# Cross-attention and a quantised FFN on one core: w1's tiles are turned by transposing transfers

## What was changed

The use "T" is gone from the ring, with its table, the four turns on TensorE and ScalarE's placing. In their place SP waits for the widening of a tile and issues four transfers with `transpose=True`, one for each block of 128x128, from `w1_b` straight to `w1T`. The next widening, and the FFN at its start, wait for the count of these transfers. A group's first tile is issued at the end of SP's part of the batch, behind the loads of x and the context; the three others stand ahead of the first three stores of x1 in the next batch.

```diff
-    w1_turn_at = w1_table(15, UN + 1, UN + 3, UN + 5)
...
-                + ([("T", w1_turn_at[b, u])] if (b, u) in w1_turn_at else []))
...
+            def turn_w1(n):
+
+                if 0 <= n < FT:
+                    sp.wait_ge(w1_bf16, n + 1)
+                    for k in range(KT):
+                        sp.dma_start(w1T[:, k, n * P:(n + 1) * P], w1_b[:, k * P:(k + 1) * P], transpose=True
+                                     ).then_inc(w1_over, 16)
+
             def batch(b, first, last):
...
                     for t in range(TT):
+                        if t < 3:
+
+                            turn_w1(4 * (b - 1 - W1_FROM) + 1 + t)
                         store_x1(b - 1, t)
...
                     load_x(b + 2)
                     load_c(b + 2)
+                turn_w1(4 * (b - W1_FROM))
...
-                elif kind == "T":
-                    pe.wait_ge(w1_bf16, i + 1)
-                    for k in range(KT):
-                        tr = pe.transpose(bank.bitcast(BF16)[:, cut(k)], w1_b[:, cut(k)], ident_b[:, :])
-                    tr.then_inc(w1_turned, 1)
...
-            pe.wait_ge(w1_placed, FT)
+            pe.wait_ge(w1_over, 16 * KT * FT)
...
                 if n > 0:
-                    act.wait_ge(w1_turned, n)
+                    act.wait_ge(w1_over, 16 * KT * n)
                 act.copy(w1_b[:, :], w1_8[:, :]).then_inc(w1_bf16, 1)
-
-            def w1_place(n, bank):
-                act.wait_ge(w1_turned, n + 1)
-                act.copy(w1T[:, :, n * P:(n + 1) * P],
-                         bank.bitcast(BF16)[:, 0:4 * P].rearrange("p (k n) -> p k n", k=4)).then_inc(w1_placed, 1)
...
-                        if use[0] == "T":
-                            w1_place(use[1], work_bank[ring_place(b, use)])
```

More of the change, by code:

```diff
@@ L117, in build @@
     w1_widen_at = w1_table(14, UN, UN + 2, UN + 4)
-    w1_turn_at = w1_table(15, UN + 1, UN + 3, UN + 5)
     def main_uses(b, u):
         return ((fill_first if b == 0 else fill_back).get(u, []) + (fill_last if b == B - 1 else fill if b > 0 or u > 0 else {}).get(u, [])
-                + ([] if b == B - 1 else fill_next.get(u, []))
-                + ([("T", w1_turn_at[b, u])] if (b, u) in w1_turn_at else []))
+                + ([] if b == B - 1 else fill_next.get(u, [])))
     def small_uses(b, u):
@@ L390, in build @@
         hmax_all = sem("hmax_all")
-        w1_int8, w1_bf16, w1_turned, w1_placed = (sem(f"w1_{n}") for n in ("int8", "bf16", "turned", "placed"))
+        w1_int8, w1_bf16, w1_over = (sem(f"w1_{n}") for n in ("int8", "bf16", "over"))
         x_int8, x_bf16, x_turned, x_placed = (sem(f"x_{n}") for n in ("int8", "bf16", "turned", "placed"))
@@ L708, in emptied @@
                 b, use = ring_uses[i]
-                kinds, signal = ((GROUPS, groups_done) if use[0] in GROUPS else ("T", w1_placed) if use[0] == "T"
-                                 else (OTHERS, work_done))
+                kinds, signal = (GROUPS, groups_done) if use[0] in GROUPS else (OTHERS, work_done)
                 pe.wait_ge(signal, number(kinds, b, use) + 1)
```

## What the kernel has to compute

```python
def quant_weight_int8_perchannel(w):
    s = maximum(max(abs(w), axis=1, keepdims=True), EPS) / 127.0
    q = clip(round(w / s), -128.0, 127.0) * s
    return q, s[:, 0]
...
x = x + xattn(layernorm(x), ctx_1024, ctx_1024, Wq, bq, Wk, bk, Wv, bv, Wo, bo)
...
xq, s_in = quant_act_uint8(layernorm(x))
wq, s_w = quant_weight_int8_perchannel(w1)
h = relu(einsum('btd,fd->btf', xq, wq) + quant_bias_int32(b1, s_in, s_w))
```

## Baseline

| What | us |
|---|---|
| Time, median of three runs (917.1 to 918.65) | 917.61 |
| The profiled execution's own time | 918.19 |
| Its span | 916.4 |
| TensorE (PE) busy, of the span | 877.0 |
| VectorE (DVE) busy | 728.3 |
| ScalarE (ACT) busy | 560.1 |
| GpSimd (POOL) busy | 434.4 |
| 260 to 360 us: PE, DVE, ACT busy | 97.33, 81.16, 60.67 |
| 360 to 460 us: PE, DVE, ACT busy | 98.14, 83.89, 64.84 |
| 460 to 560 us: PE, DVE, ACT busy | 98.49, 81.47, 63.82 |
| 600 to 650 us (batch 7): PE, DVE, ACT busy | 44.91, 36.20, 31.45 |

### One profiled run, no edit

One profiled execution on the slowest core, in us unless ns is written; L12 is line 12 of the kernel. 1 busy time (PEld: TensorE's weight loads), 2 busy tenths in 40 slices (PEclk: granted clock), 3 DMA queues, 4 the chain that ended last, 5 costly groups with the idle time before them and its releaser, 6 DMA issues.

```text
span 916.4 us, 19585 instructions
## 1 busy us (share of the span) xinstructions
PE 877.0 (96%) x6860; PEld 596.4 (65%) x6860; DVE 728.3 (79%) x2225; ACT 560.1 (61%) x1703; POOL 434.4 (47%) x485
## 2 busy tenths in 40 slices
PE   7899999999999999999999999998999999999997
PEld 7677767777777777776777777775755544444443
DVE  5667678878778888887987887876678888788898
ACT  4556656665565656656665665766567533299983
POOL 2447755874875677586577668655600000000001
PEclk9999999999999999999999999999999999999999
DMA  9500210130222212032032021006356666779973
GB/s 305 178 1 2 93 59 24 59 139 24 71 92 70 70 64 88 25 104 93 24 117 93 14 68 62 13 25 232 103 167 236 241 222 224 253 253 334 348 273 115
DMA packets 49425, 114.00 MB, mean 124 GB/s; under 512 B 8112, under 2 KB 8112, under 8 KB 48304
## 3 DMA queue, kind: packets, MB, share of 16 engines
q1 hardware_dynamic: 48272, 112.75, 35.5%
q10 hardware_dynamic: 1056, 0.00, 0.1%
HBM read 77.61 MB, written 35.13 MB: 123 GB/s over the span
## 4 chain that ended last, share of the span: by engine, by line
PE 59%; DVE 22%; issue 10%; ACT 7%; DMA 1%; POOL 1%; SPq 0%; ACTq 0%; DVEq 0%
PE banks L694 19%; PE banks L927 12%; PE banks L959 11%; PE banks L799 5%; ACT probs L1019 4%; PE banks L788 4%; PE banks L818 4%; DVE neg_max L1279 3%; DVE banks L1266 3%; PE banks L735 3%; DVE pT L1288 2%; DVE banks L1274 2%; DVE res_stats L1253 1%; DMA c_nat<-in_ctx 1%; PE banks L825 1%
## 5 line engine op out<-in xcount | busy, mean ns | idle before, releaser
L626 POOL TENSOR_TENSOR pT<-pT,sides_T 128x512 f32<-128x512 f32 x128 | 165.5, 1293 | 127.5 <-ACT pT L1029 126.1
L1019 ACT ACTIVATE probs<-banks,neg_max 128x128 f32<-128x128 f32 x512 | 181.3, 371 | 38.5 <-DVE neg_max L1279 35.9
L635 POOL TENSOR_TENSOR probs<-probs,recip 128x512 f32<-128x512 f32 x128 | 134.2, 1058 | 68.6 <-DVE recip L1284 68.0
L1266 DVE COPY_PREDICATED banks<-below,banks 128x256 f32<-128x256 int32 x256 | 96.7, 423 | 73.8 <-issue 73.3
L1029 ACT COPY pT<-banks 128x512 f32<-128x512 f32 x128 | 75.1, 587 | 111.3 <-PE banks L799 111.3
L927 PE MATMUL banks<-xqT,w1T 128*128 128x512 bf16 x512 | 117.2, 379 | 0.0
L959 PE MATMUL banks<-w2T,hq 128*128 128x512 bf16 x492 | 106.7, 379 | 1.9 <-DVE hq L1519 1.9
L1019 ACT ACTIVATION_READ_ACCUMULATOR probs<-banks,neg_max 128x1 f32 x512 | 107.4, 210 | 0.0
L1279 DVE TENSOR_REDUCE neg_max<-banks 128x2 f32<-128x256 f32 x256 | 95.8, 416 | 0.0
L818 PE MATMUL banks<-pT,v 128*32 128x128 f32 x2048 | 82.9, 279 | 12.6 <-DVE pT L1288 11.5
L1288 DVE TENSOR_TENSOR pT<-banks,sides_T 128x512 f32<-128x512 f32 x128 | 87.1, 680 | 4.3 <-ACT pT L1029 4.0
(11 more groups left out here) (179 smaller groups left out, 2003.7 us busy)
## 6 DMA issues: line engine op xcount, KB each, us to landing
h_groups<-ring SPq DMA_DIRECT2D x14, 768.0 KB, 3.8
c_nat<-in_ctx SPq DMA_DIRECT2D x8, 1024.0 KB, 7.4
x_rows<-res SPq DMA_DIRECT2D x32, 256.0 KB, 2.0
x_in<-x_rows SPq DMA_DIRECT2D x32, 256.0 KB, 4.0
x_res<-x_rows SPq DMA_DIRECT2D x32, 256.0 KB, 4.8
h_groups<-ring SPq DMA_DIRECT2D x14, 512.0 KB, 2.9
x_nat<-in_x SPq DMA_DIRECT2D x8, 768.0 KB, 4.9
res<-in_x SPq DMA_DIRECT2D x24, 256.0 KB, 3.7
```

The costliest lines, as they stand in the source:

```text
L626: pool.tensor_tensor(pT[:, 2, :].rearrange("p (h q) -> p h q", h=HG), pT[:, 0, :].rearrange("p (h q) -> p h q", h=HG), sides_T[:, 1, :].un ...
L635: pool.tensor_tensor(probs[:, r, :, :], probs[:, r, :, :], recip[:, r, :].unsqueeze(2).to_broadcast([P, HG, P]), ALU.mult).then_inc(probs_ ...
L1019: last = act.activation(probs[:, r, h, :], score_bank[h][:, n * 2 * P:n * 2 * P + P], ACT.Exp, scale=-1.0, bias=neg_max[:, r, h:h + 1], ac ...
L1266: last = dve.copy_predicated(four[:, :, 0, :], below[:, :].bitcast(I32).unsqueeze(1).to_broadcast([P, 2, P]), four[:, :, 1, :])
```

## Forecast, written ahead of the run

TensorE was taken to bound the kernel from batch 3 to early batch 7; 13 turns x 0.33 = 4.3 us, less short waits, gave about 4.0 us gained, the transfers adding nothing: 913.6 us, between 911.3 and 920.

## On the chip

New time over old: 0.9974, so close to no change.

The kernel after the change takes 916.01 us (median of 20 runs), the kernel before 918.51 us in the runs beside it. The ratio is 0.9974, with a 95% interval of 0.9965 to 0.9983: faster by 0.26%, about 2.4 us. The forecast was 4.0 us.

A forecast was written before the change was run, and what follows sets the result against it.

The forecast's parts named there:

- how many turns count: On TensorE, batch 3 to early batch 7: 13 of the sixteen w1 turns count in full, 13 x 0.33 = 4.3 us.
- 0.3 us for short waits: On TensorE: a little of the 4.3 us gain is lost to short waits, leaving about 4.0 us.
- The price of one turn: On TensorE between products and values: a turn costs 0.33 us, from its start at 355.75 to the values at 356.08 us.
- The last batch: Three of the sixteen turns fall there, where TensorE is fed idle products; their removal was counted as nothing.
- The transfers: Four 32 KB transposing transfers a tile, from SP: on no engine's path if they land before the next widening.
- The estimate of 3 to 5 us: A tile's four transfers, issued back to back from SP, should overlap and take 3 to 5 us in all.
- The rival: Transfers run serially, 10.8 us against some 8.8 between widenings; ScalarE waits 24 us, kernel about 938 us; slower by over 0.2%: 0.18.
- The stores of x1: On SP, behind the transfers of tiles 1 to 3, whose widenings precede the stores' own releases: should move little.
- ScalarE's sixteen placings: On ScalarE, 0.58 us each: their removal was counted as nothing, as ScalarE isn't the limit there.

## Afterwards

### Why the forecast had the direction right and the gain too large

**The main cause.** Only eight of the sixteen dropped turns stood on the path that sets the end, those in steps 15 and 1 of a batch, and each was worth 0.235 us on the mean. In the trace that is 1.88 us: the stretch that the change touches, from step 14 of batch 3 to step 15 of batch 7, went from 305.28 to 303.40 us (steps are counted here from one of ScalarE's copies of turned probabilities to the next). Timed, the ratio is 0.9974 (0.9965 to 0.9983), about 2.4 us, and its interval holds the 1.88 us. With the turns of steps 15 and 1 alone handed to transfers the stretch took 303.47 us, so the whole gain (timed 0.9975, 0.9962 to 0.9988); with those of steps 3 and 5 alone it took 305.43 us, so nothing of it (timed 1.0008, 0.9997 to 1.0018).

**The step that failed: how many turns count.** The forecast took TensorE's busy share of 97 to 98.5% in stretches of 100 us to mean that each turn outside the last batch is paid for in full. It counted 13, the sixteen less three in the last batch, and took off 0.3 us for short waits. Seven of the 13 were paid for; the six in steps 3 and 5 were worth nothing, as without them TensorE waits there for VectorE or ScalarE. What the busy share leaves over is a few short waits: in batch 5 of the kernel before, 77 us long, the trace lists three on TensorE, 1.5 us together. In step 3 one of them stands right behind the turn: the values wait for VectorE's masked probabilities, 0.34 us with the turn and 0.58 us without, and with the transposes there done twice the step still took 5.67 us. In step 5 TensorE doesn't wait while the turn is there; without it the values came sooner, and the scores behind them then waited 0.20 us for ScalarE's copy of the Q group, so that the step kept its 5.65 us. With the transposes done twice that step grew, by 0.19 us: it had just room for one turn. None of this needed a run to be seen: in the trace of the kernel before, batch 2 has no turn, and its steps 3 and 5 take 5.67 and 5.69 us, against 5.66 and 5.65 us in batch 5, which has them. Only steps 15 and 1 are longer there, 5.18 and 5.17 us against 4.99 us.

**The price of one turn was too high.** The forecast read 0.33 us from the start of the turn to that of the values. The right difference is from the product ahead of the turn to the values, 0.56 us with the turn and 0.31 us without it, 0.25 us in that place and 0.235 us on the mean of the eight. Where the forecast had 13 x 0.33 = 4.3 us, its 13 turns at 0.235 us would have given 3.1 us, and the true eight at 0.33 us 2.6 us: the count was the larger miss.

**The last batch.** Its three turns were counted as nothing. One of them, in step 1, was worth 0.24 us (5.18 to 4.94 us), as in the batches ahead of it; the two in steps 3 and 5 were worth nothing there too.

**The transfers.** That they stand on no path was right: with all 64 left out, and the waits for them too, the stretch takes 303.44 us, against 303.40 us with them. The estimate of 3 to 5 us for a tile's four was short: it is 6.1 to 8.5 us from the first issue to the last landing. SP alone spends 4.9 to 5.9 us on issuing them, 1.23 us each at the median against 0.43 us for its plain transfers, and each lands 2.4 us after its issue began. The rival, ScalarE waiting 2 us at each of 12 widenings, didn't come about, but the closest tile had only 0.6 us to spare. The stores of x1 were to move little; in batches 4 to 7, counted from the start of the batch's step 0, SP issues the first of them 5.2 to 6.2 us later than before and the second 3.7 to 4.6 us later. Nothing on the path waits for them, as the steps keep their lengths. In the Trainium skill, the page "DMA: Bandwidth & Descriptors", in "Rules for kernel authors", says that a transfer under 64 KB pays mostly overhead. The trace agrees, though it compares two kinds of transfer: 32 KB transposing land after 2.4 us, plain 128 KB took 2.7 us.

**ScalarE's sixteen placings** were rightly counted as nothing: ScalarE is busy 8.2 us less (560.1 to 551.9 us), and the eight placings that went with the turns of steps 3 and 5 brought nothing. In steps 15 and 1 it is the turn and not the placing that costs: with the transposes done twice and one placing as before, these steps grew by 0.22 and 0.24 us.

### What to carry to other kernels

Before pricing what leaves a busy engine, find a pass of the same loop that lacks it and subtract the lengths of the same step: that shows at once which copies are paid for and which stand in a wait for another engine. Do it over two steps where the start that marks a step can shift: here one step alone gave 0.19 us (5.18 against 4.99 us), two gave 0.23 us (9.14 against 8.91 us), close to the 0.235 us that a run then measured. Price a removed instruction from its predecessor to its successor, with and without it, not from its own start. Where small gains are read from two profiled executions, compare stretches between the same instructions, as a disturbance elsewhere can be larger than the gain.

### What the runs showed of the hardware

TensorE's clock fell to 1.2 GHz (granted 0.50) for about 3 us in batch 0 of one execution of six profiled, after an idle time of 2.12 us that the other five pass at the same place with a granted clock of 1.00. It cost 1.5 us, most of the gain under study. An issue of a transposing transfer of 32 KB keeps SP for 1.23 us at the median (1.09 to 2.16 us), nearly three times the 0.43 us of its plain transfers. Four of them issued one behind the other overlap: the last lands 6.1 to 8.5 us after the first issue began, where four times 2.4 us would be 9.6 us.
